# The artanh of a row norm: one logarithm of a reciprocal, or the difference of two logarithms

**Profile.** One profiled execution on the slowest core, in us unless ns is written; L12 is line 12 of the kernel. 1 busy time (PEld: TensorE's weight loads), 2 busy tenths in 40 slices (PEclk: granted clock), 3 DMA queues, 4 the chain that ended last, 5 costly groups with the idle time before them and its releaser, 6 DMA issues.

```text
span 110.0 us, 1814 instructions; the slowest of 8 cores (109.2 to 110.0 us)
## 1 busy us (share of the span) xinstructions
PE 99.4 (90%) x568; PEld 78.6 (71%) x568; DVE 76.7 (70%) x293; ACT 55.0 (50%) x118; POOL 44.9 (41%) x74
## 2 busy tenths in 40 slices
PE   5999999999999999999999989999899878899700
PEld 4787589999984888558734657599699667789600
DVE  3431989999200426889679931689998999899881
ACT  4225999572900412950974656650412748458900
POOL 5043000400699100403602773377605968871450
PEclk9999999999999999999999999999999999999975
DMA  3898999100000000000000000000000000000113
GB/s 95 134 369 204 365 305 333 66 0 0 0 0 0 0 6 0 3 3 0 0 0 0 0 0 0 6 0 3 0 3 6 0 0 0 0 0 3 48 48 95
DMA packets 3597, 5.76 MB, mean 52 GB/s; under 512 B 386, under 2 KB 1668, under 8 KB 3588
## 3 DMA queue, kind: packets, MB, share of 16 engines
q1 hardware_dynamic: 3588, 5.65, 17.4%
HBM read 5.13 MB, written 0.52 MB: 51 GB/s over the span
## 4 chain that ended last, share of the span: by engine, by line
PE 69%; DVE 16%; POOL 6%; issue 3%; ACT 2%; POOLq 1%; DVEq 0%
PE PS_CONV L1155 12%; PE PS_D L1149 11%; PE PS_D L1246 6%; PE PS_K L1155 5%; PE PS_K L1174 3%; PE PS_D L1162 3%; PE PS_CONV L1341 3%; PE PS_K L1341 3%; PE PS_D L1174 3%; POOL SD L373 3%; PE PS_K L1149 3%; PE PS_K L1162 2%; DVE ST L733 2%; POOL T L392 2%; PE PS_D L1194 2%
## 5 line engine op out<-in xcount | busy, mean ns | idle before, releaser
L373 POOL TENSOR_TENSOR SD<-MV,POW 128x2 f32<-128x2 f32 x12 | 8.5, 710 | 15.5 <-DVE MV L743 15.5
L1155 PE MATMUL PS_CONV<-H1H,WH 128*128 128x256 f32 x36 | 10.5, 293 | 0.0
L1155 PE MATMUL PS_CONV<-H1H,WL 128*128 128x256 f32 x36 | 10.2, 282 | 0.0
L1155 PE MATMUL PS_CONV<-H1L,WH 128*128 128x256 f32 x36 | 10.1, 281 | 0.0
L1162 PE MATMUL PS_D<-ONER 128*128 128x512 f32 x24 | 8.5, 492 | 1.4 <-POOL ONER L315 1.4
L1246 PE MATMUL PS_D<-A,MSG 128*128 128x512 f32 x16 | 7.2, 592 | 0.0
L1155 PEld LDWEIGHTS PS_CONV<-H1H,WH 128*128 128x128 f32 x36 | 6.8, 189 | 0.4 <-issue 0.2
L1155 PEld LDWEIGHTS PS_CONV<-H1L,WH 128*128 128x128 f32 x36 | 6.8, 189 | 0.4 <-issue 0.2
L792 DVE TENSOR_TENSOR STR<-PS_D,STL 128x512 fp32r<-128x512 f32 x2 | 1.4, 692 | 8.2 <-ACT STL L505 8.2
L399 POOL TENSOR_TENSOR ADJ<-ADJ,IDENT 128x512 f32<-128x512 f32 x2 | 2.6, 1290 | 10.5 <-DMA IDENT<-in_ident 10.5
L349 POOL TENSOR_TENSOR X_IN<-LATE,X_IN 128x512 f32<-128x512 f32 x2 | 2.6, 1292 | 10.5 <-ACT LATE L523 10.5
(11 more groups left out here) (237 smaller groups left out, 309.2 us busy)
## 6 DMA issues: line engine op xcount, KB each, us to landing
ADJ<-in_adjT SPq DMA_DIRECT2D x2, 1024.0 KB, 12.5
LATE<-in_even SPq DMA_DIRECT2D x1, 576.0 KB, 7.5
LATE<-in_gates SPq DMA_DIRECT2D x1, 576.0 KB, 12.1
X_IN<-in_xT SPq DMA_DIRECT2D x2, 256.0 KB, 3.8
LATE<-in_odd SPq DMA_DIRECT2D x1, 512.0 KB, 5.4
out<-OUT SPq DMA_DIRECT2D x4, 128.0 KB, 1.8
WF<-in_plain SPq DMA_DIRECT2D x1, 256.0 KB, 13.1
LATE<-in_less SPq DMA_DIRECT2D x1, 256.0 KB, 13.0
```

The lines of the kernel that those rows point to most:

```text
L373: Q.tensor_tensor(SD[g][:, layer, 1, of_half(half)], MV[g][:, layer, 2, of_half(half)], POW[:, 1, 0:2], ALU.pow).then_inc(ev[f"ln{layer}_r ...
L1155: last = mm(out, w[:, at_col + k * P:at_col + (k + 1) * P], h[:, k:k + PH], start=(k == 0 and i == 0), stop=(k == count - 1 and i == 2))
```

**Starting point.**

- median of 3 runs: 112.17 us (111.98 to 112.26)
- profiled execution: 111.81 us, span of its slowest core 110.0 us
- busy over the span: PE 99.4, DVE 76.7, ACT 55.0, POOL 44.9 us
- 76 to 80 us: DVE 3.75 of 4.00, ACT 1.17
- 80 to 84 us: PE 4.00 of 4.00, DVE 3.79, ACT 0.30
- 84 to 87 us: DVE 2.50 of 3.00, ACT 1.79
- 87 to 90 us: DVE 2.72 of 3.00, PE 1.87, ACT 2.29
- supports(0,0) on PE: from 82.32 us, 16 matmuls in 1.95 us
- first tanh on ACT: 88.91 us, 0.20 us; its reader on DVE begins at 89.37 us

**Task.**

```python
def _artanh(x):
    return jnp.arctanh(jnp.clip(x, -1 + 1e-07, 1 - 1e-07))
def logmap0(x):
    n = _norm(x)
    return _artanh(SQRT_C * n) * x / (SQRT_C * n)
...
x_tangent = logmap0(x)
support_t = jnp.einsum('bij,bjd->bid', adj, x_tangent)
return project(expmap0(support_t))
...
x = _layernorm(x + _L1_gnn_ref(x, adj, ...), axis=-1)
x = _layernorm(x + _L2_gnn_ref(x, adj), axis=-1)
```

**Modification.** One minus the norm and its reciprocal leave VectorE. ScalarE takes Ln(1 - z) and Ln(1 + z), both by the activation's own scale and bias, as soon as z is there, and VectorE subtracts the first from the second before it multiplies with the scale.

```diff
             def artanh_log(g, half):
                 at = of_half(half)
-                act.wait_ge(ev["rec_ready"], half_of(half, g))
-                A(T[g][:, 7, at], T[g][:, 5, at], ACT.Ln, bias=MINUS[:, :], scale=2.0).then_inc(ev["ln_ready"], 1)
+                act.wait_ge(ev["z_ready"], half_of(half, g))
+                A(T[g][:, 4, at], T[g][:, 3, at], ACT.Ln, bias=ONES[:, :], scale=-1.0)
+                A(T[g][:, 7, at], T[g][:, 3, at], ACT.Ln, bias=ONES[:, :]).then_inc(ev["ln_ready"], 1)
...
                 V.reciprocal(t(8), t(2)).then_inc(ev["far_ready"], 1)
                 dve.wait_ge(ev["z_ready"], n)
-                V.tensor_scalar(t(4), t(3), -1.0, 1.0, ALU.mult, ALU.add).then_inc(ev["oneminus"], 1)
                 V.tensor_tensor(t(9), t(3), t(3), ALU.mult).then_inc(ev["w_sq"], 1)
-                dve.wait_ge(ev["oneminus"], n)
-                V.reciprocal(t(5), t(4)).then_inc(ev["rec_ready"], 1)
...
                 dve.wait_ge(ev["ln_ready"], n)
+                V.tensor_tensor(t(5), t(7), t(4), ALU.subtract).then_inc(ev["ln_ratio"], 1)
                 dve.wait_ge(ev["scaled_far"], n)
-                V.tensor_tensor(t(0), t(7), t(21), ALU.mult).then_inc(ev["main_f"], 1)
+                dve.wait_ge(ev["ln_ratio"], n)
+                V.tensor_tensor(t(0), t(5), t(21), ALU.mult).then_inc(ev["main_f"], 1)
```

More of the change, by code:

```diff
@@ L67 @@
     "agg1_done z1_ready shift_ready shift3_ready x2_ready "
-    "nrm_ready sd_safe z_ready oneminus rec_ready ln_ready w_sq ser1 ser2 far_ready near_scale scaled_far "
+    "nrm_ready sd_safe z_ready ln_ready ln_ratio w_sq ser1 ser2 far_ready near_scale scaled_far "
     "scaled_near main_f f_ready xt_ready agg2_done "
@@ L105, in adj_resnorm_kernel @@
         ONES = sb("ONES", [P, 1])
-        MINUS, TWO_LESS = sb("MINUS", [P, 1]), sb("TWO_LESS", [P, 1])
+        TWO_LESS = sb("TWO_LESS", [P, 1])
         POW = sb("POW", [P, 2, C])
@@ L321, in _ @@
             Q.memset(ONES[:, :], 1.0)
-            Q.memset(TWO_LESS[:, :], -2.0)
-            Q.memset(MINUS[:, :], -1.0).then_inc(s_pad_set, 1)
+            Q.memset(TWO_LESS[:, :], -2.0).then_inc(s_pad_set, 1)
             def batch_norms():
```

**Estimate beforehand.** The prediction took VectorE's chain of dependent two-column instructions, busy nearly all the time, as the bound where the change acts. Savings and added waits summed to +0.05 to +0.2 us, giving 112.3 us, range 111.95 to 112.65.

**Effect.** New time over old: 1.0057, so slower.

| | before | changed |
|---|---|---|
| median of 6 runs | 112.08 us (111.90 to 112.26) | 112.60 us (112.57 to 113.15) |
| ratio | | 1.0057, 95% interval 1.0037 to 1.0076 |
| spans of the eight cores in the profiled execution | 109.2 to 110.0 us | 110.0 to 111.4 us |
| busy on the slowest core: PE, DVE, ACT, POOL | 99.4, 76.7, 55.0, 44.9 us | 99.4, 76.8, 55.7, 45.0 us |

The change made the kernel 0.52 us slower. The busy times show nothing: VectorE lost two instructions per half and gained one, and its sum stayed where it was, 76.7 and 76.8 us.

The account below looks back on a forecast made before the run.

Parts of the forecast that it names:

- within 0.3%: Outcome that the time stays inside the 0.3% band (0.34 us) of the kernel before; chance 0.68.
- Head of each half: Start of the series on VectorE: it waits for the square 0.20 us instead of 0.29 us, saving 0.09 us.
- Price of the subtraction: End of each half on VectorE: main_f waits for the new subtraction, 0.20 us more at each half.
- Graph 0: First graph's halves: DINV stays at 77.98, FX group ends near 82.75 instead of 82.46, TensorE loses 0.1 us at most.
- VectorE idles 0.36 us before 84.97, which absorbs its own lateness: VectorE's idle time after the first graph's halves, 0.36 us, was to take up the lateness VectorE had gathered.
- Graph 1: Second graph's halves: 0.09 and 0.02 us saved before the first tangent, 0.17 us lost at the second: +0.05 us.
- Sum: Whole kernel: all gains and losses together make it 0.05 to 0.2 us slower.
- ScalarE and the tanh: ScalarE: first logarithms 0.3 us earlier, table load at most 0.1 us later, tanh with 0.2 us to spare.
- The way to slower that I had named: ScalarE's second Ln pushes table load and tanh by 0.4 us, both lags reach the end: 112.6 us; slower had chance 0.20.

**Why the prediction was right or wrong.**

The median went from 112.08 to 112.60 us, by 0.52 us (ratio 1.0057, interval 1.0037 to 1.0076). I had forecast 112.3 us, a lag of 0.05 to 0.2 us, with "within 0.3%" as the likeliest outcome and 0.20 for slower. The time lies within my range, but the likeliest outcome did not come.

The main cause is the subtraction that the change puts into VectorE's chain of dependent instructions. With only the subtraction and its wait left out (the output then lacks ln(1-z)), the kernel took 111.98 us against 111.97 us of the kernel before alongside, ratio 1.0001, and FX, the scaled rows for TensorE, of the last half began 0.33 us earlier than before the change instead of 0.52 us later; a gap of 0.12 us in graph 0, told below, is gone in that run too. With only such an instruction added to the kernel before, FX of the last half and the last output came 0.79 us later.

- **Head of each half: right.** Dropping one-minus and reciprocal was forecast to save 0.09 us ahead of the series, since the series then waits for the square. The distance fell from 0.29 to 0.20 us. Two VectorE instructions fewer buy less than 0.1 us, because only the longest dependent path counted.
- **Price of the subtraction: mis-sized.** I took 0.20 us from start to start, the distance of two dependent instructions. It was 0.26 us, four times, because main_f, its reader, has a long-met wait written ahead of the one just being met. With that long-met wait moved ahead of the subtraction the distance was 0.19 us, the kernel took 112.29 us, ratio 1.0030, and the lag at the end fell from 0.51 to 0.30 us.
- **Graph 0: mis-sized.** FX of (0,1) was forecast 0.29 us late and came 0.52 us late. I had held that DINV would not move, since GpSimd's power ends just ahead of it; it came 0.08 us earlier. So the first half cost 0.26 - 0.08 us; the second cost 0.26 - 0.09 us and a gap of 0.12 us that I could not foresee from the trace before. That is 0.47 of the 0.52 us; 0.05 us stays with small shifts. One more instruction at the start of VectorE's program moved that gap one instruction forward, six moved it to the residual ahead of the tangent: it belongs to a place in the instruction stream. TensorE was forecast to lose 0.1 us at most on graph 0; ScalarE's reading of its result began 0.16 us later.
- **The step that failed: "VectorE idles 0.36 us before 84.97, which absorbs its own lateness".** The idle time ended at a small instruction that waits for ScalarE, but the next, the factor of graph 1, waits for GpSimd's power of the moments, 1.01 us long and started by VectorE's moments of half (1,0). These moments come after FX of (0,1) in VectorE's order and were as late as it. Against the kernel before, GpSimd's start lagged 0.49 us and the factor 0.30 us on core 1 (0.52 and 0.33 us against the reduction): only 0.19 us was absorbed, not all, since before the change the power was done 0.22 us ahead of the factor and now 0.03 us. 0.33 us of the loss passed through here.
- **Graph 1: mechanism right, size off.** Forecast +0.05 us from its factor to its last FX, measured 0.52 - 0.33 = 0.19 us. Up to the first FX it was -0.04 us (forecast -0.11), behind it +0.23 us (forecast +0.17). Two subtractions at 0.06 us more each give 0.05 + 0.12 = 0.17 us.
- **Sum.** 0.33 + 0.19 = 0.52 us at FX of (1,1), and 0.51 us at the last output: everything behind it is VectorE's chain with GpSimd's powers in it, which passes a lag on.
- **ScalarE and the tanh: right that they do not bind here, wrong in both sizes.** The first logarithm of half (0,1) began 0.41 us earlier after its factor (forecast 0.3), but VectorE takes the second, which began 0.20 us earlier. The table load moved 0.32 us against the reduction, not 0.1, and the spare time was 0.15 us, not 0.2: where VectorE does wait for the tanh, it begins 0.31 us after the tanh's start, and before the change it began after 0.46 us. With the second logarithm alone in the kernel before, the time was 112.16 us against 111.97, ratio 1.0020 (1.0010 to 1.0030), and the last output came 0.22 us later. In the changed kernel VectorE is later than that by itself and hides it. The way to slower that I had named, the second logarithm, was thus a real cost but not the one that set this time. It also takes from any gain: without the subtraction, of the 0.33 us gained on VectorE, 0.10 us was lost at the tanh, and 0.18 us more at a gap ahead of a norm's moments (BATCH_NORM_AGGREGATE) in the last layer, whose cause is open.

The Trainium skill, "ScalarE: Activation LUTs", section "What ACT_TABLE_LOAD costs", gives about 1283 ns for a table load; the trace agrees with 1.28 us. The same section adds a drain of about 1380 ns to every switch of sets. Here the load begins 0.02 us after the last logarithm ends and the tanh 1.29 us after the load does, so the whole switch took 1.31 us and the measurement differs.

**What to carry to other kernels.**

On tiles of two columns count the dependent steps on the path, not instructions: two were taken off VectorE's side branch and one put on its spine, and the spine decided. Order the waits so that the instruction behind a fresh result has only that one to meet (the long-met one put on an earlier instruction). Before calling an idle gap slack, look at what the instruction after the gap waits for as well; here it was a third engine whose start moved with the very engine that was late.

**What the runs showed of the hardware.**

- On VectorE a long-met wait written ahead of the one just being met cost its instruction 0.06 to 0.07 us (0.26 against 0.19 us from start to start); an instruction with the fresh wait written first and the met one behind it took 0.19 us.
- VectorE's stream has a place at which it stood still for 0.12 us, or for 0.30 us when one more instruction had moved it: 0.1 to 0.3% of this kernel's time by where a program happens to have it. Without the subtraction it stood still for 0.19 us at another place.
- With one more dependent instruction per tangent in the kernel before, TensorE's granted clock fell in one profiled execution to a mean of 0.79 from 88 to 96 us on one core, after idle times of 0.81 and 0.95 us, and that core ended 1.15 us behind the others (last OUT 32.67 against 31.52 us after the reduction); the other seven kept the full clock, one of them after idle times of 0.80 and 0.95 us. In all four timed executions of that kernel the longest core had a mean clock of 0.964 to 0.967 over its span.
